# Token choice and experts in two passes of two batches, the first behind attention at once, in a fused transformer block

### What is the reference?

```python
h = _L0_tok_ref(x, W, gamma)                       # patches to tokens
h = jnp.concatenate([h, txt], axis=1)              # (4, 768, 256)
h = h + attention(_layernorm(h))                   # causal, 16 heads of 64, gated
h = h + _L0_ffn_ref(_layernorm(h), gate_w, w1, w2)

def _L0_ffn_ref(x, gate_w, w1, w2):
    cap = 192                                      # 2.0 * 768 / 8
    probs = softmax(einsum('BTC,CE->BTE', x, gate_w), axis=-1)
    top_p, top_idx = jax.lax.top_k(transpose(probs, (0, 2, 1)), cap)
    xin = jnp.take_along_axis(x[:, None], top_idx[..., None], axis=2)
    h = gelu(einsum('BElC,ECH->BElH', xin, w1))    # 256 -> 1024, exact gelu
    y = einsum('BElH,EHC->BElC', h, w2) * top_p[..., None]
    return jnp.zeros((B, T, C)).at[b_idx, top_idx].add(y)
```

### What does the change do?

The choice and the experts run in two passes of two batches each, 16 jobs of one expert on 384 rows in place of 8 of 768, all in one block with attention. The choice for batches 0 and 1 is spread over pairs 22 to 30 on VectorE, its rows fetched from DRAM by then; the first gathers and the weights of the first experts are fetched and cut in the last pairs, in buffers that lie over ones that attention no longer uses. The last router runs between the first jobs, and the choice for batches 2 and 3 is spread over jobs 2 to 6. Every weight is loaded and cut twice, once in each pass, in cuts of 512 columns in place of 256: ScalarE makes the four high parts of a layer, GpSimd three of the low parts and VectorE one. The product with the router's probability moves from VectorE to ScalarE. The probabilities of a batch are turned by one transpose in place of six.

```diff
+    PASSES = 2
+    PER_PASS = B // PASSES
+    JOBS = PASSES * E
...
+    TOP_AT = {22: (4, 5), 23: (6, 6), 24: (4, 5), 25: (5, 5), 26: (3, 5), 27: (5, 5), 28: (4, 4), 29: (5, 2),
+              30: (0, 5)}
+
+    TOP_JOB = {2: (6, 8), 3: (8, 8), 4: (8, 8), 5: (8, 8), 6: (8, 3)}
...
+        W_CUTS = 4
+        W_LOW = 3
+        WCOLS = 512
...
+            def cut_low(eng, layer, j, i, done):
+                raw, cols = raw_cut(layer, j, i)
+                hi, lo = (w1s if layer == 1 else w2s)[j % 2]
+                eng.wait_ge(w_cut_hi, W_CUTS * unit(layer, j) + i + 1)
+                eng.tensor_tensor(lo[:, cols], raw, hi[:, cols], ALU.subtract).then_inc(done, 1)
...
# GpSimd, behind its last pair
+                fetch_rows(1)
+                for i in range(W_LOW):
+                    cut_low(pool, 1, 1, i, w_lo_pool)
+                for i in range(W_LOW):
+                    cut_low(pool, 2, 0, i, w_lo_pool)
+                for j in range(JOBS):
+                    if 2 <= j + 2 < JOBS and j not in (E - 2, E - 1):
+                        fetch_rows(j + 2)
+                    if j > 0:
+                        scatter_rows(j - 1)
+                    if j + 2 < JOBS:
+                        for i in range(W_LOW):
+                            cut_low(pool, 1, j + 2, i, w_lo_pool)
+                    if j + 1 < JOBS:
+                        for i in range(W_LOW):
+                            cut_low(pool, 2, j + 1, i, w_lo_pool)
+                    if j == E - 2:
+                        fetch_rows(E)
+                        fetch_rows(E + 1)
...
# TensorE, behind its last pair
+                weigh_values(NP - 1, 1, tuple(range(NT)))
+                pe.wait_ge(mt_copied, 2 * NP)
+                pe.wait_ge(at_lo, 2 * (NP - 1))
+                first_layer(0, (0, 1))
+                turn_outputs(NP - 1, 0)
+                first_layer(0, (2,))
+                turn_outputs(NP - 1, 1)
+                first_layer(0, (3, 4))
+                project_out(OUT_LAST, 0)
...
+                first_layer(1, range(HC))
+                turn_rows(2, 0)
+                second_layer(0, 0)
+                last_x2(0)
+                turn_rows(2, 1)
+                second_layer(0, 1)
+                last_logits(0)
+                second_layer(0, 2)
+                last_x2(1)
...
+                for j in range(2, JOBS):
+                    if j == E - 1:
+
+                        for t in range(TH):
+                            second_layer(j, t)
+                        turn_rows(j + 1, 0)
+                        turn_rows(j + 1, 1)
+                        first_layer(j + 1, (0, 1))
+                        turn_rows(j + 2, 0)
+                        first_layer(j + 1, (2, 3))
+                        turn_rows(j + 2, 1)
+                        first_layer(j + 1, (4, 5, 6, 7))
+                        continue
+                    more = j + 2 < JOBS and j != E - 2
+                    if j + 1 < JOBS:
+                        first_layer(j + 1, range(HC))
+                    if more:
+                        turn_rows(j + 2, 0)
+                    second_layer(j, 0)
+                    if more:
+                        turn_rows(j + 2, 1)
+                    second_layer(j, 1)
+                    second_layer(j, 2)
...
# ScalarE, inside the loop over jobs
+                        for k in range(HC):
+                            gelu(j + 1, k)
+                            if j == 0 and k < W_CUTS:
+                                cut_high(2, 0, k)
+                            elif j == 0:
+                                cut_high(1, 2, k - W_CUTS)
+                            elif j + 2 < JOBS and k % 2 == 1:
+                                cut_high(1, j + 2, k // 2)
...
# VectorE, inside the pairs
+                def top_steps(n, hd, slot):
+
+                    if n not in TOP_AT:
+                        return
+                    k = sum(sum(TOP_AT[m]) for m in TOP_AT if m < n) + sum(TOP_AT[n][0:hd])
+                    c = TOP_AT[n][hd]
+                    for i in range(c * slot // NPIECE, c * (slot + 1) // NPIECE):
+                        top_step(0, k + i)
```

More of the change, by code:

```diff
@@ L162, in fusion_block_kernel @@
         p_stored = sem("p_stored")
-        rows_in = sem("rows_in")
+        rows_in = [sem(f"rows_in_{g}") for g in range(PASSES)]
         pick = sem("pick")
@@ L166, in fusion_block_kernel @@
         picks_stored = sem("picks_stored")
-        picks_in = sem("picks_in")
+        picks_in = [sem(f"picks_in_{g}") for g in range(PASSES)]
         row_id = sem("row_id")
-        w_raw_in = sem("w_raw_in")
+        w_raw_in = [sem(f"w_raw_in_{k}") for k in range(4)]
         w_cut_hi = sem("w_cut_hi")
-        w_cut_lo = sem("w_cut_lo")
-        ids_copied = sem("ids_copied")
-        gathered = [[sem(f"gathered_{u}_{half}") for half in range(2)] for u in range(2)]
+        w_lo_pool = sem("w_lo_pool")
+        w_lo_dve = sem("w_lo_dve")
+        ids_ready = sem("ids_ready")
+        gathered = [sem(f"gathered_{u}") for u in range(2)]
         scattered = sem("scattered")
@@ L182, in fusion_block_kernel @@
         y_ready = sem("y_ready")
+        lr_full = sem("lr_full")
+        lr_free = sem("lr_free")
         fence = sem("fence")
@@ L202, in fusion_block_kernel @@
         H_CREDIT = 4
[L204 to L312, removed]
-                    for b, i in values_at(n, slot):
-                        fill(("v", b, i), True)
@@ new lines, in fusion_block_kernel, with sb, over @@
+        W_CUTS = 4
+        W_LOW = 3
+        WCOLS = 512
+        OUT_LAST = B * COUPLES - 1
+        SIZE = {F32: 4, F32R: 4, U32: 4, F16: 2, BF16: 2}
+        start, end = {}, [-(-nc.sbuf_base // 32) * 32]
+        def sb(name, shape, dt):
+            cols = SIZE[dt]
+            for d in shape[1:]:
+                cols *= d
+            start[name] = end[0]
+            end[0] += -(-cols // 32) * 32
+            return nc.alloc_sbuf_tensor_at(name, shape, dt, offset=start[name])
+        def over(name, shape, dt, first, after=0):
+            return nc.alloc_sbuf_tensor_at(name, shape, dt, offset=start[first] + after)
@@ new lines, in fusion_block_kernel @@
+        ident = sb("ident", [P, P], F32)
+        wq_raw = sb("wq_raw", [P, DC, INNER], F32)
+        wk_raw = sb("wk_raw", [P, DC, INNER], F32)
+        wv = [sb(f"wv_{s}", [P, DC, VCOLS], F32R) for s in ("hi", "lo")]
+        wp = [[sb(f"wp{u}_{s}", [P, 2, DC, P], F32R) for s in ("hi", "lo")] for u in range(2)]
+        xT = [sb(f"xT_{s}", [P, DC, N], F32R) for s in ("hi", "lo")]
+        h_even = sb("h_even", [P, NT, D], F32)
+        img = sb("img", [P, GRID, IMG], F32)
+        tok_w = sb("tok_w", [P, TAPS, D], F32)
@@ new lines, in fusion_block_kernel @@
+        R = PER_PASS * E
+        row_u = sb("row_u", [2 * R, 3], U32)
+        row_base = sb("row_base", [2 * R, 4], F32)
+        picks = [sb(f"picks_{g}", [P, E, 2, TH], F32) for g in range(PASSES)]
+        ids = [sb(f"ids_{g}", [P, E, TH], U32) for g in range(PASSES)]
+        top_bytes = 4 * HALF
+        router = [over(f"router_{i}", [2 * R, HALF], F32, "img", top_bytes * i) for i in range(2)]
+        halves = over("halves", [2 * R, 2, CAP], F32, "img", top_bytes * 2)
+        second = over("second", [R, 2, CAP], F32, "img", top_bytes * 3)
@@ new lines, in fusion_block_kernel @@
+        best = over("best", [R, 2, CAP], F32, "img", top_bytes * 4)
+        keep = over("keep", [R, 2, CAP], F32, "img", top_bytes * 5)
+        top_i = over("top_i", [2 * R, CAP], U32, "img", top_bytes * 6)
+        w_bytes = 4 * DC * HID
+        row_bytes = 4 * TH * D
+        h_bytes = 4 * HC * HALF
+        w_raw = over("w_raw", [P, 4, DC * HID // 2], F32, "wq_raw")
+        w1s = [[over(f"w1_{u}_{s}", [P, DC * HID], F32R, home, w_bytes * i) for i, s in enumerate(("hi", "lo"))]
+               for u, home in enumerate(("wv_hi", "wp0_hi"))]
@@ new lines, in fusion_block_kernel @@
+        w2s = [[over(f"w2_{u}_{s}", [P, HC * D], F32R, home, w_bytes * i) for i, s in enumerate(("hi", "lo"))]
+               for u, home in enumerate(("wo_hi", "v_hi"))]
+        rows = [over("rows_0", [P, TH, D], F32, "wp0_hi", 2 * w_bytes), over("rows_1", [P, TH, D], F32, "h_even")]
+        gT = [[over(f"gT{u}_{s}", [P, DC, HALF], F32R, home, after + row_bytes * i)
+               for i, s in enumerate(("hi", "lo"))]
+              for u, (home, after) in enumerate((("cut_q_hi", 0), ("v_hi", 2 * w_bytes)))]
@@ new lines, in fusion_block_kernel @@
+        h32 = over("h32", [P, H_CREDIT, HALF], F32, "v_hi", 2 * w_bytes + 2 * row_bytes)
+        hT = [[over(f"hT_{u}_{s}", [P, HC, HALF], F32R, home, after + h_bytes * i)
+               for i, s in enumerate(("hi", "lo"))]
+              for u, (home, after) in enumerate((("key_both", 0),
+                                                 ("v_hi", 2 * w_bytes + 2 * row_bytes + 4 * H_CREDIT * HALF)))]
```

(351 more changed lines are left out.)

2531 lines of the change are left out of this document (1218 added, 1313 removed).

### Where does the old version spend its time?

How to read it: one execution, slowest core, us unless ns; L and a number is a source line. 1 busy time by engine, 2 the same in 40 slices (tenths; PEclk the granted TensorE clock), 3 DMA queues, 4 the chain that set the end, 5 groups by cost and what they waited for, 6 DMA issues and landing times.

```text
span 1231.6 us, 27644 instructions
## 1 busy us (share of the span) xinstructions
PE 1049.3 (85%) x10264; PEld 902.7 (73%) x10264; DVE 789.8 (64%) x2303; ACT 662.6 (54%) x1572; POOL 611.7 (50%) x659
## 2 busy tenths in 40 slices
PE   1488998999998899999899999995206999999996
PEld 1356886788786788788678877864106999999996
DVE  2556669777868767867877786664682555555551
ACT  0245665666555567656466656662104555666650
POOL 4036654666654567555466655661303344444433
PEclk9689999999999999999999999998557999999999
DMA  7223321223431114331231232111204443444522
GB/s 167 63 60 66 76 55 40 62 61 63 106 86 40 40 41 94 77 89 41 47 72 41 64 81 66 41 40 47 77 3 122 95 94 71 113 115 111 120 27 26
DMA packets 71964, 86.13 MB, mean 70 GB/s; under 512 B 16870, under 2 KB 67126, under 8 KB 71846
## 3 DMA queue, kind: packets, MB, share of 16 engines
q1 hardware_dynamic: 53040, 64.01, 20.1%
q0 software_dynamic: 10576, 17.13, 7.6%
q10 hardware_dynamic: 8230, 3.42, 1.6%
HBM read 33.89 MB, written 12.73 MB: 38 GB/s over the span
## 4 chain that ended last, share of the span: by engine, by line
PE 70%; DVE 19%; DMA 4%; issue 3%; ACT 2%; POOL 1%; SPq 1%; POOLq 0%; ACTq 0%; DVEq 0%
PE pj_b L527 20%; PE y_b L1613 11%; PE h_b L1613 11%; PE mx_b L555 4%; PE st_b L573 4%; PE st_b L575 4%; DVE mx_b L1049 3%; PE o_b L599 3%; PE o_b L603 3%; PE o_b L601 3%; DMA img<-in_x 2%; DVE mx L1052 2%; PE tr_b L614 2%; PE st_b L578 1%; DVE top_i L1793 1%
## 5 line engine op out<-in xcount | busy, mean ns | idle before, releaser
L503 POOL TENSOR_TENSOR p_lo<-p,p_hi 128x512 f16<-128x512 f32 (+1 forms) x384 | 394.4, 1039 | 318.7 <-ACT p_hi L884 315.7
L883 ACT ACTIVATE p<-st_b 128x512 f32<-128x512 f32 (+1 forms) x384 | 207.7, 541 | 142.5 <-PE o_b L603 68.9
L884 ACT ACTIVATE p_hi<-st_b 128x512 f16<-128x512 f32 (+1 forms) x384 | 208.3, 542 | 0.0
L1049 DVE CUSTOM_DVE_ANT_0 mx_b<-mx_b,mask_q 128x128 f32<-128x128 f32 (+3 forms) x384 | 164.1, 467 | 23.3 <-PE mx_b L555 23.2
L575 PE MATMUL st_b<-query_max,key_max 65*128 65x512 f16 (+3 forms) x512 | 156.2, 311 | 0.0
L573 PE MATMUL st_b<-query_both,key_both 128*128 128x512 f16 (+3 forms) x512 | 150.2, 312 | 5.5 <-DMA query_max<-m_row 4.7
L599 PE MATMUL o_b<-v_hi,p_hi 128*128 128x65 f16 x1344 | 142.5, 197 | 3.3 <-DVE heads_out L1074 1.7
L555 PE MATMUL mx_b<-key_both,query_both 128*128 128x512 f16 (+3 forms) x512 | 127.5, 316 | 18.2 <-DVE mx L1049 8.6
L601 PE MATMUL o_b<-v_lo,p_hi 128*128 128x64 f16 x1344 | 141.9, 195 | 0.0
L603 PE MATMUL o_b<-v_hi,p_lo 128*128 128x65 f16 x1344 | 141.9, 196 | 0.0
L599 PEld LDWEIGHTS o_b<-v_hi,p_hi 128*128 128x128 f16 x1344 | 125.0, 99 | 21.9 <-issue 6.7
(11 more groups left out here) (168 smaller groups left out, 2816.7 us busy)
## 6 DMA issues: line engine op xcount, KB each, us to landing
w_raw<-in_L_ffn_w SPq DMA_DIRECT2D x16, 1024.0 KB, 6.5
query_both<-cut_q_hi SPq DMA_DIRECT2D x128, 96.0 KB, 2.2
query_max<-cut_q_lo SPq DMA_DIRECT2D x64, 96.0 KB, 2.2
key_both<-cut_k_hi SPq DMA_DIRECT2D x64, 96.0 KB, 2.2
key_both<-cut_k_lo SPq DMA_DIRECT2D x64, 96.0 KB, 2.2
key_max<-cut_k_hi SPq DMA_DIRECT2D x64, 96.0 KB, 2.2
ffn_rows<-xn SPq DMA_DIRECT2D x4, 768.0 KB, 4.1
out<-h_even SPq DMA_DIRECT2D x2, 768.0 KB, 5.1
```

What stands on the lines that cost most here:

```text
L503: pool.tensor_tensor(p_lo[:, hd, at:at + w], p32[:, e % RING32, 0:w], p_hi[:, hd, at:at + w], ALU.subtract).then_inc(p_lo_done, 1)
L883: act.activation(p32[:, e % RING32, 0:w], st_b[:, i % 2, 0:w], ACT.Exp, scale=SCALE)
L884: act.activation(p_hi[:, hd, at:at + w], st_b[:, i % 2, 0:w], ACT.Exp, scale=SCALE).then_inc(st_free, 1)
L1049: r = dve.tensor_tensor_reduce(scores, scores, mask_q[:, 512 - w:512], 1.0, MASKED, ALU.add, ALU.max, mx[:, hd, col:col + 1])
```

### How long did it take before?

| what | value |
|---|---|
| time, median of 3 runs | 1233.54 us (1230.1 to 1233.68) |
| the profiled execution's own time | 1233.39 us |
| its span | 1231.6 us |
| mean granted TensorE clock | 0.937 |
| TensorE busy | 1049.3 us, 85% |
| VectorE / ScalarE / GpSimd busy | 789.8 / 662.6 / 611.7 us |

### What happened to the run time?

Change in run time: +4.7%.

The kernel after takes 1290.65 us (median of 4 runs, 1288.05 to 1293.51) against 1232.61 us for the kernel before: 1.0474 times as long, 95% interval 1.0446 to 1.0503. It is 58 us slower, where 61 us faster was forecast.

What follows compares the result with a forecast made beforehand. TensorE was taken to bound the kernel in attention and the experts, with a hole between them. Sum: 1233.5 - 82 + 8 (first choice) + 6 (border) + 2 (cuts) + 5 (stalls) = 1172 us, range 1148 to 1205.

Steps and rivals of the forecast that it cites:

- The hole is worth 82 us: From 838 to 938 us TensorE idles 77.8 us; filling that, plus 4.3 us from slow first experts, gives about 82 us.
- GpSimd has 16.5 us of work in a job of 18.3, and 5 us are lost in stalls over all jobs: Expert jobs: GpSimd's gathers, scatters and six cuts, in strict order, make it the tightest helper; stalls cost 5 us.
- Selection in attention, 43 us on VectorE, 8 us on the path: First pass's choice inside attention: 78 steps of some 0.55 us on VectorE, a sixth to a quarter on TensorE's path.
- Selection in the jobs: room enough: Second choice, spread over expert jobs where VectorE has room; no cost was set down for it.
- Border 6 us, cuts in the last pairs 2 us: Between passes, picks through DRAM and gathers beside only one second layer cost 6 us; cuts in attention's last pairs 2.
- The strongest way to the other side: Expert jobs: GpSimd's weight cuts queue behind scatters, 23.5 us per job, 83 us more, 1255 us; chance of slower 0.04.

### Why was the prediction wrong?

The main cause: VectorE's subtractions that read two operands from SBUF stand still while GpSimd subtracts, often for a whole run of GpSimd's subtractions. The change gave GpSimd three quarters of the low parts of the weights, in runs of up to six, at the time when VectorE makes the low parts of the hidden layer. In the kernel before GpSimd cut weights only for the first expert, beside the selection, and no hidden subtraction took over 0.617 us; after, single ones took up to 6.6 us. The 128 of them took 128.4 us in all, where 128 times the median of 0.56 would be 72. While one is held VectorE's queue stands, and behind that TensorE, whose granted clock was 0.81 to 0.92 over the stretches of the experts where it had been 1.00. With one wait that moved GpSimd's cuts behind the hidden subtractions, all work kept, the time fell from 1290.65 to 1238.49 us, 52 of the 58 us by which the change was slower. With the cuts moved to VectorE it fell to 1221.12 us.

The trace of the kernel before showed the conflict already, in attention, where VectorE joins maxima with both operands in SBUF while GpSimd subtracts the low parts of the probabilities (minimum, median, maximum in ns):

```profile
L1058 DVE TENSOR_TENSOR mx<-mx x64: 141/160/1098, 68.7 to 825.8; 128x2 f32<-128x2 f32 x64
```

Each of the 12 that took over 0.3 us ended 0.01 to 0.02 us behind a subtraction on GpSimd. Each had waited for a single one, so the longest took 1.1 us.

Step by step:

- *The hole is worth 82 us.* The hole did go: where TensorE had worked 22 of 100 us, it is busy at least 74% of every stretch from 876 to 1251 us. A job was taken at 18.3 us, which is not what the trace of the kernel before gives: its experts end 35.2 us apart, and half is 17.6. With the cuts moved to VectorE a job of the second pass takes 17.3 us, so TensorE's own time for a job stood; what was set against the 82 us was too small.
- *GpSimd has 16.5 us of work in a job of 18.3, and 5 us are lost in stalls over all jobs.* This is the step that failed most: 5 us were set down, and the one wait that moved GpSimd's cuts took 52 us off. The addition was done for GpSimd alone. Jobs 10 to 14 took 20.5 us and jobs 3 to 6 25.8 us, and the subtractions that lengthened them stood on VectorE. The 0.72 us taken for a cut of 256 columns was measured beside max, find-index and replace steps, which stream one operand from SBUF and were never held (at most 0.55 us in every run), so that row could not show a conflict.
- *Selection in attention, 43 us on VectorE, 8 us on the path.* It cost 24 us: with each step reading 16 columns in place of 384 (which leaves out the choice of tokens) VectorE's steps shrank by 27.3 us and the pairs by 24.0 us. VectorE had been busy 72 of 100 us there, but TensorE waits for maxima at fixed places of VectorE's order, and a step ahead of them delayed them at nearly its full length. Another 6.4 us went to pair 22, where the first step waits for the router's rows from DRAM; the sum had no term for that.
- *Selection in the jobs: room enough.* Steps of 16 columns there took 14.7 us off as the kernel stands, and about 8 us with the cuts on VectorE. The term was missing. (That edit also gathers other rows, those of tokens 0 to 191; no run separates the two.)
- *Border 6 us, cuts in the last pairs 2 us.* The jobs on both sides of the border took 47.4 us together where two jobs of 17.3 make 34.6, so 13 us: too small. Pairs 30 and 31 took 13.7 us more, but no run separates the cuts from the other new work there (steps, the first gathers), so what the cuts cost stays open.
- *The strongest way to the other side* (weights late because GpSimd's cuts queue behind scatters, 23.5 us a job, 1255 us) had the right engine and nearly the right length of a job, but the wrong chain: from 1000 to 1200 us TensorE waited 3.5 and 2.3 us for GpSimd's cuts, against 20.3 and 9.2 us in two groups of waits for VectorE's low parts of turned rows. With GpSimd's work unchanged and only later, GpSimd was busy 85% of the second pass and TensorE 96%. The chance of 0.04 for a slower kernel was too low: an engine reckoned 90% full whose work is new in a stage deserves more.

With the cuts on VectorE and both selections over 16 columns (the choice of tokens left out) the time is 1189.25 us. So the forecast of 1172 us was that of a schedule in which the helpers cost next to nothing; the three causes named here (held subtractions, steps in attention, steps in the jobs) are 101 of the 119 us between it and the measured time.

On the main cause the Trainium skill bears with the page "SBUF — State Buffer", section "Who interferes with whom": "A DVE instruction with two SBUF inputs contends with a GpSimd instruction that reads SBUF". The trace agrees: the same subtraction takes 0.56 us alone and up to 6.6 us beside a run, and one with an input in PSUM takes 0.56 us in the midst of a run. The section "SBUF: two separate sides" of that page of the Trainium skill has whichever of the two starts first hold the shared ports for its whole instruction. Here a subtraction on VectorE that began 0.26 us ahead by the records waited for a whole run of four, and others, as at 1154.09 us with the wait added, for a single one; the measurement decides.

### What carries over to other kernels?

Before moving element-wise work from one helper to another, look at what the other helpers do at that time and where their operands lie: of two engines that both have idle time one can still hold the other up, and the one held may be the one that TensorE waits for. A single instruction with the median of before and a maximum ten times as long, overlapping a run on another engine, is the sign; moving the run in time tests it with no change of work. And work added to an engine with idle time can cost nearly its full length (24.0 of 27.3 us here) if it stands in order ahead of what the critical engine waits for: count the slack at that place, not over the stage.

### What did the runs show of the hardware?

I had not expected how long a hold lasts. VectorE's subtraction of 0.56 us, both operands in SBUF, issued just ahead of four back-to-back subtractions of 128 x 512 on GpSimd, ended only after all four: it took 6.27 us, and VectorE did not come in between two of GpSimd's instructions. That is not so in every run: with the wait added, a weight cut on VectorE at 1154.09 us took 1.25 us and ended 0.55 us behind the third subtraction of a run of six, without waiting for the other three. What decides between the two is not shown.

In the kernel after, all 26 VectorE subtractions of this kind that took over 0.75 us ended 0.41 to 0.56 us behind the end of a GpSimd subtraction. GpSimd's indirect DMAs did not hold them: the 54 hT_lo that overlapped indirect DMAs and no subtraction took at most 0.61 us.

GpSimd's cut of 512 columns has a median of 1.30 us with the wait added and 1.73 us without it, but in a run the cuts begin 1.25 us apart in both: the longer records overlap, so a run is no slower for them.
